# Attention layer with routed experts: all four score products of a pair of heads issued together, with new bank use and new orders on three engines

**Profile.** The page is one execution under the profiler, slowest core; times in us unless marked ns, Lnnn a source line. Parts: engine busy times, 40 slices in busy tenths (PEclk is TensorE's granted clock), DMA queues, the critical chain, the costliest instruction groups (busy, mean ns, idle before and its releaser), DMA issues. The chain is left out here.

```text
span 1139.3 us, 27285 instructions
## 1 busy us (share of the span) xinstructions
PE 1083.8 (95%) x8477; PEld 857.6 (75%) x8478; DVE 857.8 (75%) x2576; ACT 862.5 (76%) x2050; POOL 691.7 (61%) x882
## 2 busy tenths in 40 slices
PE   7899999999999999999999999999897799999993
PEld 4677777777777777776777777766697799999993
DVE  6788889889889889988988998887363244446775
ACT  5788888888888888888888888878673466666661
POOL 3554545775675676567567656657566665566663
PEclk9999999999999999999999999999998999999997
DMA  7667677676676666666666766878623322234552
GB/s 205 207 195 207 198 233 200 186 197 169 183 198 174 180 198 179 173 199 183 175 196 180 193 177 179 245 225 257 192 73 125 79 71 75 73 95 126 155 165 66
DMA packets 138223, 193.27 MB, mean 170 GB/s; under 512 B 19320, under 2 KB 110976, under 8 KB 138096
## 3 DMA queue, kind: packets, MB, share of 16 engines
q1 hardware_dynamic: 128944, 174.84, 54.6%
q0 software_dynamic: 9152, 16.88, 4.7%
HBM read 103.27 MB, written 90.33 MB: 170 GB/s over the span
## 5 line engine op out<-in xcount | busy, mean ns | idle before, releaser
L789 POOL TENSOR_SCALAR shared<-shared,rinv 128x512 f32<-128x512 f32 x512 | 350.0, 694 | 277.2 <-DVE rinv L1019 275.3
L857 ACT ACTIVATE shared<-shared,nmax 128x512 f32<-128x512 f32 x512 | 366.0, 716 | 106.5 <-DVE nmax L1013 99.0
L1013 DVE CUSTOM_DVE_ANT_0 shared<-bank,shared 128x512 f32<-128x512 f32 x512 | 334.1, 681 | 11.6 <-PE bank L1262 10.6
L824 POOL DMA_INDIRECT y_dram<-yb,home x158 | 171.8, 1087 | 113.6 <-issue 76.9
L1029 DVE STREAM_TRANSPOSE turned<-shared 128x512 f32<-128x512 f32 x256 | 166.7, 689 | 12.5 <-issue 10.0
L1388 PE MATMUL bank<-shared,act_h 128*128 x1264 | 161.6, 282 | 13.8 <-DVE yb L1131 6.3
L1388 PEld LDWEIGHTS bank<-shared,act_h 128*128 128x128 f32 x1264 | 151.9, 196 | 20.1 <-issue 19.6
L357 POOL DMA_INDIRECT xs_dram<-copies,slot x128 | 134.2, 1048 | 34.0 <-issue 23.0
L1278 PE MATMUL bank<-idn,shared 128*128 128x128 f32 x1024 | 149.1, 277 | 5.5 <-POOL shared L789 3.3
L888 ACT ACTIVATE act_h<-bank,shared 128x256 f32<-128x256 f32 x316 | 124.8, 478 | 29.3 <-remote 13.8
L1278 PEld LDWEIGHTS bank<-idn,shared 128*128 128x128 f32 x1024 | 116.2, 140 | 40.9 <-POOL shared L789 18.8
(11 more groups left out here) (154 smaller groups left out, 1894.5 us busy)
## 6 DMA issues: line engine op xcount, KB each, us to landing
pt_dram<-turned SPq DMA_DIRECT2D x512, 128.0 KB
pt_d<-pt_dram SPq DMA_DIRECT2D x128, 512.0 KB
xb<-xs_dram SPq DMA_DIRECT2D x79, 129.0 KB
shared<-in_experts SPq DMA_DIRECT2D x16, 514.0 KB
shared<-y_dram SPq DMA_DIRECT2D x32, 256.0 KB
shared<-roll_dram SPq DMA_DIRECT2D x4, 768.0 KB, 9.5
y_dram<-yb,home POOLq DMA_INDIRECT x158
xs_dram<-pad_sb SPq DMA_DIRECT2D x17, 129.0 KB
```

The costliest lines, as they stand in the source:

```text
L789: pool.tensor_scalar(tile, tile, rinv[:, 2 * v + hh:2 * v + hh + 1], 1.0, ALU.mult, ALU.mult)\
L824: pool.indirect_dma_start(y_dram, bass.IndirectOffsetOnAxis(ap=home[:, j, c:c + 1], axis=0), yb[:, j, c, :], None, bounds_check=last_row, ...
L857: act.activation(prob[:, v, hh, :], prob[:, v, hh, :], ACT.Exp, bias=nmax[:, n:n + 1], scale=-1.0, accum_out=rsum[:, n:n + 1]).then_inc(ex ...
L1013: dve.tensor_tensor_reduce(prob[:, v, hh, :], score_bank(v, hh)[:], strips[:, 2 * i + hh, v * P:v * P + S], -1.0, BIG, ALU.add, ALU.min, n ...
```

**Starting point.**

| what | value |
|---|---|
| median of three runs | 1137.48 us (1137.14 to 1140.42) |
| profiled execution | 1141.24 us, of which the trace's span is 1139.3 us |
| PE busy | 1083.8 us, 95% of the span |
| DVE busy | 857.8 us, 75% |
| ACT busy | 862.5 us, 76% |
| POOL busy | 691.7 us, 61% |

**Task.**

```python
n = layernorm(x)
q, k, v = split_heads(n @ Wq), split_heads(n @ Wk), split_heads(n @ Wv)
scores = einsum('bhqd,bhkd->bhqk', q, k) + bias          # bias by relative position
x = x + merge_heads(softmax(scores) @ v) @ Wo
n = layernorm(x)
logits = -sum((n[:, :, None] - keys)**2, -1) + n @ rw.T + rb
topv, topi = top_k(logits, 4)
w = softmax(topv)
hidden = gelu(n @ w1[e].T + b1[e])                       # for every expert e
x = x + sum_k w[k] * (hidden[topi[k]] @ w2[topi[k]].T + b2[topi[k]])
```

**Modification.** All four score products of a pair are issued together at the head of TensorE's step. Seven banks (0 to 6) take the score tiles, the eighth tile taking bank 0 again. The other products take over banks whose tile VectorE has read: transposed weights go to banks 1 to 4, values to 5, the next queries and keys to 1 and 2, the context to bank 6 as before, and the side products (tokens, routing) to bank 4. The orders on ScalarE and VectorE are new too: VectorE takes four score tiles before its first reciprocal, its side work moves behind the eighth tile, and the queries' and keys' low parts come at the end of the step; ScalarE puts the values, queries and keys behind five exponentials instead of two. The transposed tokens of the next batch move from the seventh and eighth pair to the seventh alone. The experts' part is untouched. The core of the diff:

```diff

             return divmod(b * NPR + i - k, NPR)

+        aside_bank, far_bank = banks[4], banks[5]
+        values_bank, queries_bank, keys_bank = banks[5], banks[1], banks[2]
+
         def score_bank(v, hh):
-            return ps_s[(2 * v + hh) % 4]
+            return banks[(2 * v + hh) % (TILES - 1)]
+
+        def weights_bank(b, i, v, hh):
+            return ps_t[hh] if (b, i) == (LAST, NPR - 1) else banks[1 + 2 * (v - 2) + hh]

         def route_bank(n):

-            return ps_a if n == LAST else ps_t[1]
+            return ps_a if n == LAST else aside_bank

         def run_steps(step, drain):

...
             def weights_t(b, i, v, hh):

                 act.wait_ge(t_rdy, (b * NPR + i) * 4 + 2 * (v - 2) + hh + 1)
-                act.activation(pt_e[:, hh, :, (v - 2) * P:(v - 1) * P], ps_t[hh][:].rearrange("p (j q) -> p j q", j=TC), ACT.Copy)\
+                act.activation(pt_e[:, hh, :, (v - 2) * P:(v - 1) * P], weights_bank(b, i, v, hh)[:].rearrange("p (j q) -> p j q", j=TC),
+                               ACT.Copy)\
                     .then_inc(pt_cp, 1)

             def context(b, i):
...
                 one, two, up = before(b, i, 1), before(b, i, 2), pair_after(b, i, 1)
                 if exists(two[0]):
                     context(*two)
-                if i == NPR - 1 and b < LAST:
-                    tokens_hi(b + 1)
                 exps(b, i, 0, 0)
                 exps(b, i, 0, 1)
                 if exists(one[0]):
                     weights_t(*one, 2, 0)
-                if (b, i) == (0, 0):
-                    values(0, 0, ps_t[1])
-                if goes_on(up[0]):
-                    values(*up, ps_a)
+                exps(b, i, 1, 0)
                 if exists(one[0]):
                     weights_t(*one, 2, 1)
+                exps(b, i, 1, 1)
+                if (b, i) == (0, 0):
+                    values(0, 0, banks[3])
+                if exists(one[0]):
                     weights_t(*one, 3, 0)
+                    weights_t(*one, 3, 1)
+                exps(b, i, 2, 0)
                 if goes_on(up[0]):
-                    queries_hi(*up, ps_a)
-                if exists(one[0]):
-                    weights_t(*one, 3, 1)
-                if goes_on(up[0]):
-                    keys_hi(*up, ps_t[0])
-                exps(b, i, 1, 0)
+                    values(*up, values_bank)
+                    queries_hi(*up, queries_bank)
+                    keys_hi(*up, keys_bank)
                 if i in ROUTE_ACT and exists(b - 1):
                     route_act(act, b - 1, ROUTE_ACT[i])
-                exps(b, i, 1, 1)
+                if i == NPR - 2 and b < LAST:
+                    tokens_hi(b + 1)
                 if (b, i) == (LAST, NPR - 1):
                     act.wait_ge(at_rdy, 2)
                     load_at(act, at, par_at, 0)
-                exps(b, i, 2, 0)
                 exps(b, i, 2, 1)
                 exps(b, i, 3, 0)
                 if (b, i) == (LAST, NPR - 1):
...
                 n = 2 * v + hh
                 if v >= 2 and hh == 0 and (b, i) != (0, 0):
                     dve.wait_ge(t_rdy, (b * NPR + i - 1) * 4 + 2 * (v - 2) + 2)
+                if v < 2 and hh == 0 and (b, i) != (0, 0):
+                    dve.wait_ge(tr_rdy, (b * NPR + i - 1) * 4 + 2 * v + 2)
                 dve.wait_ge(s_rdy, b * CHUNKS + TILES * i + n + 1)
                 dve.nop(nofuse=True)
                 if b == 0 and n == 0:
...
                     dve.scalar_tensor_tensor(rk[:], keys_sb[:], 2.0, rw_sb[:], ALU.mult, ALU.add).then_inc(rk_rdy, 1)
                 else:
                     dve.wait_ge(kk_rdy, 1)
-                    dve.tensor_tensor(lconst[:], lrow[:], ps_t[1][:, 0:NE], ALU.subtract).then_inc(lc_rdy, 1)
+                    dve.tensor_tensor(lconst[:], lrow[:], aside_bank[:, 0:NE], ALU.subtract).then_inc(lc_rdy, 1)

             def weights_lo(n, cols, order):
                 dve.wait_ge(w_hi_rdy, order)
                 dve.tensor_tensor(w_lo[n][:, cols], stage[n][:, cols], w_hi[n][:, cols].bitcast(F32), ALU.subtract)\
                     .then_inc(w_lo_rdy, 1)
+
+            def early_extras(b, i):
+
+                if i == NPR - 2 and b < LAST:
+                    normalise(dve, b + 1, 0, xn, rstd_rdy, xn_rdy)
+                if i == 3 and exists(b - 1):
+                    route_dve(dve, b - 1, 3)

             def extras(b, i):

...
                 up = pair_after(b, i, 1)
                 scores(b, i, 0, 0)
                 scores(b, i, 0, 1)
-                extras(b, i)
-                reciprocal(b, i, 0)
                 scores(b, i, 1, 0)
                 scores(b, i, 1, 1)
+                reciprocal(b, i, 0)
+                early_extras(b, i)
+                scores(b, i, 2, 0)
+                scores(b, i, 2, 1)
                 turn_blocks(b, i, 0)
+                scores(b, i, 3, 0)
+                reciprocal(b, i, 1)
+                scores(b, i, 3, 1)
+                extras(b, i)
                 if goes_on(up[0]):
-                    queries_lo(*up, ps_a)
-                    keys_lo(*up, ps_t[0])
-                scores(b, i, 2, 0)
-                reciprocal(b, i, 1)
-                scores(b, i, 2, 1)
-                scores(b, i, 3, 0)
+                    queries_lo(*up, queries_bank)
+                    keys_lo(*up, keys_bank)
+                if i == NPR - 2 and b < LAST:
+                    tokens_lo(b + 1)
                 turn_blocks(b, i, 1)
-                scores(b, i, 3, 1)
                 reciprocal(b, i, 2)
                 late_extras(b, i)
                 if (b, i) == (LAST, NPR - 1):
...

             def scores(b, i, v):

-                done = b * CHUNKS + TILES * i + 2 * v - 2
-                if done > 0:
-                    pe.wait_ge(neg_rdy, done)
+                n = b * NPR + i
                 if v == 0:
-                    pe.wait_ge(klo_rdy, b * NPR + i + 1)
-                    pe.wait_ge(qlo_rdy, b * NPR + i + 1)
+                    if n:
+                        pe.wait_ge(neg_rdy, TILES * n)
+                    pe.wait_ge(klo_rdy, n + 1)
+                    pe.wait_ge(qlo_rdy, n + 1)
+                elif v == 1:
+                    if n == 1:
+                        pe.wait_ge(v_cp, 1)
+                    if n >= 2:
+                        pe.wait_ge(pt_cp, 4 * (n - 1))
+                elif v == 2:
+                    if n:
+                        pe.wait_ge(v_cp, n + 1)
+                        aside_taken(*before(b, i, 1))
+                else:
+                    pe.wait_ge(neg_rdy, TILES * n + 1)
+                    if n >= 2:
+                        pe.wait_ge(c_cp, n - 1)
                 terms = ((q_lo, k_hi), (q_hi, k_lo), (q_hi, k_hi))
                 for m, (q, k) in enumerate(terms):
                     for hh in range(2):
...

                 n = b * NPR + i
                 pe.wait_ge(norm_rdy, TILES * n + 2 * v + hh + 1)
-                if v == 3:
-                    pe.wait_ge(pt_cp, 4 * n + hh + 1)
-                elif hh == 0:
-                    pe.wait_ge(klo_rdy, min(n + 2, NB * NPR))
+                if n < NB * NPR - 1:
+                    pe.wait_ge(neg_rdy, TILES * (n + 1) + 2 * (v - 2) + hh + 2)
                 else:
-                    aside_taken(b, i)
+                    pe.wait_ge(pt_cp, 4 * n + (hh + 1 if v == 3 else 0))
                 for j in range(TC):
-                    mm = pe.transpose(ps_t[hh][:, j * P:(j + 1) * P], prob[:, v, hh, j * P:(j + 1) * P], idn[:])
+                    mm = pe.transpose(weights_bank(b, i, v, hh)[:, j * P:(j + 1) * P], prob[:, v, hh, j * P:(j + 1) * P], idn[:])
                 mm.then_inc(t_rdy, 1)

             def weigh_late(b, i):

                 n = b * NPR + i
                 pe.wait_ge(pt_cp, 4 * n + 4)
+                if n < NB * NPR - 1:
+                    pe.wait_ge(neg_rdy, TILES * (n + 1) + TILES - 1)
                 for j in range(TC):
                     for hh in range(2):
                         col = (i % 2) * P + DH * hh
...
                 if i in ROUTE_PE and exists(b - 1):
                     pe.wait_ge(pt_cp, 4 * (b * NPR + i))
                     route_pe(pe, b - 1, ROUTE_PE[i])
+                if i == NPR - 2 and b < LAST:
+                    pe.wait_ge(pt_cp, 4 * (b * NPR + i))
+                    tokens_t(b + 1)

             def aside_mid(b, i):

                 if (b, i) == (0, 3):
                     pe.wait_ge(pt_cp, 4 * i)
                     pe.wait_ge(k2_rdy, 1)
-                    pe.matmul(ps_t[1][:, 0:NE], ones[:], keys2[:], start=True, stop=True).then_inc(kk_rdy, 1)
+                    pe.matmul(aside_bank[:, 0:NE], ones[:], keys2[:], start=True, stop=True).then_inc(kk_rdy, 1)
                 if i in ROUTE_PE_MID and exists(b - 1):
                     pe.wait_ge(pt_cp, 4 * (b * NPR + i))
                     route_pe(pe, b - 1, ROUTE_PE_MID[i])
-                if i == 6 and b < LAST:
```

(68 more changed lines are left out.)

**Predicted.** The prediction took TensorE to bound the attention: 1137.5 us, minus 13 for the merged score block, plus 3 for pairs with side work, gave about 1127 us, with a range of 1106 to 1150 us.

**Outcome.** Slower: a run takes 1.8% more time than it did.

| what | before | changed |
|---|---|---|
| median | 1137.88 us (10 runs) | 1157.59 us (10 runs) |
| ratio to before, 95% interval | | 1.0176 [1.0157, 1.0196] |
| span of the profiled execution | 1139.3 us | 1158.5 us |
| PE busy | 1083.8 us | 1075.0 us |
| DVE busy | 857.8 us | 855.3 us |

A forecast was written before the change was run, and what follows sets the result against it.

The forecast's parts named there:

- TensorE bounds the attention: In a steady 200 us of attention TensorE is busy 199.4 us, VectorE 175.7 and ScalarE 170.6.
- One score block instead of two saves 0.2 us a pair: At TensorE's score blocks, 0.20 us goes at each block's start and end; merging saves 13 us over 64 pairs.
- The low parts of queries and keys, made late, just fit in an ordinary pair: ScalarE and VectorE's loop to the next scores, covered by the 3.60 us weighing, should just fit a step near 12 us.
- Bank waits should not bind, since VectorE reads tiles well ahead of the transposes: At TensorE's transposes, no cost expected from waiting for score tiles' banks.
- Some 3 us for the pairs with side work: In routing or normalising pairs, VectorE's extra work stands ahead of the low parts; some 3 us taken back in all.
- The strongest way to the other side: ScalarE and VectorE's chain costs 0.8 us in about 32 side-work pairs, 26 us: 1150 us; slower by over 0.3%: chance 0.30.

**Why the prediction was wrong.**

The prediction was 1127 us with a range of 1106 to 1150, and the changed kernel took 1157.59 us, 1.8% more than before.

**The cause.** The change made the score tiles' banks serve the transposes, the projections and the eighth tile right behind the score block, so TensorE now needs each bank soon after VectorE has read it. At the same time the new order on VectorE left side work in front of such reads, directly in two places (the normalising ahead of the fifth tile, in the fourth and seventh pair of a batch, and the routing weights ahead of the seventh pair's first tile) and once by a detour (the scatters' row numbers moved behind the eighth tile, so GpSimd stood up to 4.3 us before its first scatter, where it had stood 0.2 us at most; its multiplication of weights came late, and VectorE's transposes and the next first tile with it). In 200 us of the attention TensorE was idle for 9.0 us instead of 0.6. Only the order of this side work had to be changed to undo the loss. With GpSimd's scatters moved out from between the sixth pair's first and second multiplication, and nothing else changed, the ratio to before was 1.0088 instead of 1.0176. With three pieces of VectorE's work moved instead (routing weights to the eighth pair, the next batch's normalising to the sixth, the fourth pair's normalising behind the sixth tile) it was 0.9983, and with all four moves 0.9940. So the merged block and the seven banks are no loss in themselves. Nor was it the amount of VectorE's work: in the fourth pair of the fifth batch it was busy 13.11 of 14.79 us, over the sixth and seventh together 23.73 of 26.58 us.

Part of the cost is length and not only place. Moved work also became shorter where it met less of GpSimd's multiplications: the fourth pair's normalising took 2.40 us in the changed kernel and 1.12 us behind the sixth tile. No run changed the length alone, so how the loss divides between place and length stays open.

Point by point:

- *TensorE bounds the attention.* Right for the kernel before: it was busy 199.4 of 200 us. In the changed kernel it fell to 190.95, so in two of eight pairs another engine set the step.
- *One score block instead of two saves 0.2 us a pair.* Right, and the size was near: the block takes 2.94 us against 3.16 for two halves, and the first, third, sixth and eighth pair of the fifth batch became 0.26 to 0.67 us shorter. The six pairs without a long wait gained 1.29 us in that batch, against the 1.2 us that 0.2 us a pair gives; that this agrees so well is luck, as the six lie between 0.67 us shorter and 0.27 us longer. With all four moves the kernel is about 7 us faster than before, half of the 13 us forecast for the 64 pairs.
- *The low parts of queries and keys, made late, just fit in an ordinary pair.* Right: undisturbed steps are 11.51 us, and over the whole run the trace shows TensorE's score block waiting for them twice, 2.3 us in all.
- *Bank waits should not bind, since VectorE reads tiles well ahead of the transposes.* This is the step that failed: the wait was put at nothing, and from 100 to 700 us TensorE waited 24.1 us for VectorE's reads (14.6 us at the transposes, 8.6 us in the score block, 0.9 us at the weighing), where the same list of the kernel before has no wait on VectorE. An undisturbed pair of the changed kernel shows how little room there was (start, length, engine, line, operation, tiles, count, idle before and its releaser):

```profile
516.25 0.50 PE L1288 MATMUL bank<-k_hi,q_lo 64*128 64x512 f32 x2
...
520.47 0.69 DVE L1020 CUSTOM_DVE_ANT_0 shared<-bank,shared 128x512 f32<-128x512 f32 x1 [0.52 <-PE bank L1302]
...
521.02 1.04 PE L1302 MATMUL bank<-idn,shared 128*128 128x128 f32 x8
...
521.08 0.08 DVE L1020 DVE_READ_ACCUMULATOR2_ANT nmax<- 128x1 f32 x1
```

In that pair VectorE stands idle for 0.52 us before the fifth tile and has read it 4.91 us after the block's start, while the transposes that take its bank follow at about 5.2 us (halfway through the eight that start at 4.77 us and give way to the projections at 5.58 us): some 0.8 us of slack in all, an estimate from these starts. Work of 1.81 and 2.40 us in front of that read should then cost about 1.0 and 1.6 us, and the waits are 1.02 us in the seventh pair and 1.40 us in the fourth; in the seventh, where both engines were late already, the closeness may be chance. A tile's read must be held against the moment at which its bank is wanted again, and the trace before, where the banks were others, could not give that slack.

- *Some 3 us for the pairs with side work.* Far too small, and no row stood behind it. The fourth pair lost 1.31 us and the seventh 2.67 us in the fifth batch, and the two lost 23.6 us from the second to the seventh batch. The low parts, in front of which the prediction saw the extra work, were not what it held up.
- *The strongest way to the other side: 1150 us, the chain of ScalarE and VectorE setting the step in the pairs with side work, 0.8 us in 32 of them.* The pairs were right in kind, and in the seventh VectorE did work almost without a gap (14.38 of 15.07 us). That the sum of 26 us came near the 23.6 us is luck: the loss fell on two pairs of a batch and not on four, at 1.3 and 2.6 us and not at 0.8, and through late bank reads, not through ScalarE, which was busy 10.56 of the 15.07 us. What the prediction did not see at all is the way over GpSimd: moving VectorE's row numbers later stopped an engine that TensorE's work hangs on two steps further down.

Open: the second pair's step is 0.27 us longer in the changed kernel and stayed so in all six runs that moved side work; in some of these runs single batches have steps of 12.5 to 16 us for the sixth or seventh pair that others do not have; neither was followed up.

**What to carry to other kernels.**

When banks are shared more tightly, list for each bank when it is read and when it is wanted again, and see what stands in front of the read on the reading engine: side work belongs behind the last read on which another engine waits. Look also at what the side work produces; a small result moved later (here row numbers for a scatter) can stop the engine that waits for it and everything queued behind it there. When a pair has several late reads, removing one may show nothing, because the next takes over: here two moves (routing weights to the eighth pair, the next batch's normalising to the sixth) gave no time that could be told from noise alone and 1.1% together.

**What the runs showed of the hardware.**

VectorE's small operations between SBUF tiles took longer when they met GpSimd's multiplications. The four operations that normalise 128x128 took 2.40 us beside four multiplications of GpSimd and 1.12 us when begun 0.23 us before these ended, and the product of the routing weights took 1.55 us instead of 0.58. These two lines give count and minimum, median and longest in ns, before and after the change:

```profile
L424 DVE TENSOR_TENSOR wt<-ev,einv x8: 168/575/578, 188.9 to 848.8; 128x16 f32<-128x16 f32 x8
```

```profile
L430 DVE TENSOR_TENSOR wt<-ev,einv x8: 170/1547/1552, 190.6 to 868.7; 128x16 f32<-128x16 f32 x8
```

After the change, the product in the sixth batch ran from 591.22 to 592.77 and ended with two multiplications of GpSimd (591.37 to 592.74). Before it, that of the same batch ran from 578.94 to 579.52 and ended with the first of four multiplications (578.81 to about 579.48). The shortest, 0.17 us, is in the last batch and had no multiplication beside it. With only GpSimd's scatters moved it took 0.58 us again in six of seven batches. It looks as if the operation had been held until a multiplication was through; that it was held by them is argued from these ends, no run isolates it. The Trainium skill, in SBUF — State Buffer, section "Who interferes with whom", says that VectorE and GpSimd share a pair of SBUF ports, which whoever issues first holds for the whole instruction, and that a VectorE operation with two SBUF inputs contends with GpSimd's reads. The 0.58 us fit a wait of that kind, as the operation began 0.13 us after a multiplication and ended with it. The 1.55 us agree with the contention, but not, by the starts in the trace, with the order of issue: VectorE's operation began 0.15 us before the first of the two multiplications and was held through both.
